# Segment scans of a four-layer graph network: two strands that meet in the middle, and the last phase in two passes

**Trace summary.** One profiled execution on the slowest core, in us unless ns is written; L12 is line 12 of the kernel. 1 busy time (PEld: TensorE's weight loads), 2 busy tenths in 40 slices (PEclk: granted clock), 3 DMA queues, 4 the chain that ended last, 5 costly groups with the idle time before them and its releaser, 6 DMA issues. The chain is left out here.

```text
span 5565.5 us, 55682 instructions
## 1 busy us (share of the span) xinstructions
PE 4178.9 (75%) x11431; PEld 1943.6 (35%) x11431; DVE 3751.1 (67%) x5706; ACT 2663.6 (48%) x3948; POOL 2547.0 (46%) x2763
## 2 busy tenths in 40 slices
PE   2988898887767677767878789777777787776553
PEld 1433343333323232323333334333333333334332
DVE  2666666667787877767868778666656666667553
ACT  1666666665555555554445455533344444441111
POOL 3633333207775555107647456333313322137776
PEclk8999999998889888889999999988888999887666
DMA  2111111111212121214435345222222322222220
GB/s 39 52 52 47 52 51 51 47 50 50 75 48 70 47 70 48 58 60 125 144 90 158 106 141 155 84 71 76 76 71 59 94 62 69 66 55 71 59 60 26
DMA packets 533044, 401.61 MB, mean 72 GB/s; under 512 B 359964, under 2 KB 362563, under 8 KB 532844
## 3 DMA queue, kind: packets, MB, share of 16 engines
q1 hardware_dynamic: 453620, 334.36, 19.7%
q0 software_dynamic: 76800, 64.99, 5.6%
q10 hardware_dynamic: 2444, 0.54, 0.0%
HBM read 229.96 MB, written 170.78 MB: 72 GB/s over the span
## 5 line engine op out<-in xcount | busy, mean ns | idle before, releaser
L1477 POOL DMA_INDIRECT rows<-table,gi x1000 | 979.5, 979 | 382.7 <-issue 280.0
L451 PE MATMUL PB<-R,mean_block 128*128 128x512 f32 x1776 | 935.0, 642 | 131.5 <-ACT R L676 116.3
L676 ACT ACTIVATE R<-PA,bcent 128x512 f32<-128x512 f32 x888 | 601.3, 686 | 800.0 <-PE PA L460 791.0
L678 ACT ACTIVATE R<-PB,eps 128x512 f32<-128x512 f32 x888 | 610.0, 687 | 343.4 <-PE PB L451 342.2
L1477 POOL DMA_INDIRECT rows<-in_x,gi x600 | 615.7, 1026 | 213.4 <-issue 171.3
L460 PE MATMUL PA<-Y,wcentred 128*128 128x512 f32 x888 | 494.1, 657 | 225.1 <-DVE Y L942 186.9
L905 DVE SCALAR_TENSOR_TENSOR X<-PA,bcent,R 128x512 f32<-128x512 f32 x444 | 325.9, 749 | 470.4 <-ACT R L678 460.3
L451 PEld LDWEIGHTS PB<-R,mean_block 128*128 128x128 f32 x1776 | 302.6, 198 | 747.2 <-issue 530.0
L1429 POOL COPY gi<-src_slot 128x8 int32 (+1 forms) x125 | 31.0, 248 | 1136.9 <-PE PA L437 572.0
L905 DVE SCALAR_TENSOR_TENSOR Z<-PA,bcent,R 128x512 f32<-128x512 f32 x444 | 331.6, 747 | 293.9 <-ACT R L678 292.2
L950 DVE SCALAR_TENSOR_TENSOR R<-PA,bias,R 128x512 f32<-128x512 f32 x296 | 218.4, 750 | 433.1 <-PE PA L484 301.0
(11 more groups left out here) (220 smaller groups left out, 7731.2 us busy)
## 6 DMA issues: line engine op xcount, KB each, us to landing
table<-rows_o SPq DMA_DIRECT2D x150, 256.0 KB
table<-rows_o SPq DMA_DIRECT2D x300, 128.0 KB
X<-state SPq DMA_DIRECT2D x125, 256.0 KB
SAME<-same_d SPq DMA_DIRECT2D x125, 256.0 KB
DEG<-inv_degree_d SPq DMA_DIRECT2D x100, 256.0 KB
rows<-in_x SPq DMA_DIRECT2D x98, 256.0 KB, 3.8
out<-rows_o SPq DMA_DIRECT2D x98, 256.0 KB, 2.3
state<-X SPq DMA_DIRECT2D x75, 256.0 KB, 2.0
```

What stands on the lines that cost most here:

```text
L451: mm(PB[b][:, :], mean_block[:, :], R[b][:, :], start=True, stop=True)\
L676: lambda b: fn(R[b][:, :], PA[b][:, :], ACT.Square, bias=bcent[:, c:c + 1]))
L678: lambda b: fn(R[b][:, :], PB[b][:, :], ACT.Abs_reciprocal_sqrt, bias=eps[:, :]))
L1477: g.indirect_dma_start(to[b][:, c * D:c * D + D], None, from_, column_of(gi[b], 8 * k + j))\
```

**Timings so far.**

| | before |
|---|---|
| time, median of 3 runs | 5568.16 us (5566.98 to 5570.61) |
| the profiled execution: its time, span | 5567.33 us, 5565.5 us |
| busy, share of the span | PE 75%, DVE 67%, ACT 48%, POOL 46% |
| granted TensorE clock, mean | 0.89 |
| first gather of `src`, of `d0` | 73.2 us, 1,237.9 us |
| 1,800 to 2,300 us (`d0`): PE, DVE, clock | 350 us, 398 us, 0.85 |
| 3,200 to 3,800 us (gated rounds): PE, DVE, clock | 488 us, 420 us, 0.93 |
| 5,000 to 5,250 us (`d6`): PE, DVE, POOL, clock | 167 us, 174 us, 183 us, 0.74 |
| 5,250 to 5,565 us (`d6`): PE, DVE, POOL, clock | 140 us, 154 us, 226 us, 0.65 |
| `d6`: first gather, first scan, end | 4,945.8 us, 4,988.4 us, 5,565.5 us |

**Task.**

```python
x = _layernorm(x + L0(x, ...)); x = _layernorm(x + L1(x, ...)); x = _layernorm(x + L2(x, ...))
...
    concat = jnp.concatenate([nodes[senders], nodes[receivers], edges], axis=-1)
    h = jax.nn.relu(concat @ W1 + b1)
    messages = h @ W2 + b2
    aggregated = jax.ops.segment_sum(messages, receivers, num_segments=n_nodes)
    aggregated = aggregated / jnp.maximum(degree, 1.0)[:, None]
    new_nodes = aggregated + (nodes @ Wn + bn)
```

**Patch.** The slots become two strands. The lower 64 partitions run through the first half of the slots forwards, the upper 64 through the second half backwards, so that a scan of a tile is one instruction on 128 partitions whose start value is a column of the tile before it. In the last tile the strands meet; if the segment of the two meeting slots is the same, a few one-column instructions join the halves. The upper strand's indices and edge attributes have to be had in reversed order: they are copied once, in DRAM, with a reversed access pattern. `d6` is split: `d6a` goes backwards for the destination's state, and makes the messages, which it stores; `d6b` goes forwards over them, scans and norms them, and scatters the rows.

```diff
-        ("d6", TE, ["turned_in", "src_in", "turned_edge", "edge_in", "next", "ends", "end_state", "end_degree",
-                    "hidden_mm", "hidden_relu0", "hidden_relu1", "message", "mean"] + by_row),
+        ("d6a", TE, ["turned_in", "src_in", "turned_edge", "edge_in", "end_state", "hidden_mm", "hidden_relu0",
+                     "hidden_relu1", "message", "message_in"]),
+        ("d6b", TE, ["mean"] + by_row),
...
+        same_d = dram("same_d", (TE * P, COLS + 1))
+        message_d = dram("message_d", (TE * P, COLS))
+        attr_back = {w: dram(f"attr_back{w}", (STRAND, w)) for w in (4, 16, 32)}
...
+            act.wait_ge(pad_put, 32)
+            nc.scalar.dma_start(back_pad[:, :], id_pad[:, SLOTS - STRAND:SLOTS + 1][:, ::-1],
+                                allow_slow_non_contiguous=True).then_inc(ids_back, 16)
+
+            def turn_back(w):
+
+                halves = lambda x: x.rearrange("r (k f) -> k r f", k=2)
+                nc.scalar.dma_start(halves(attr_back[w][PAD:STRAND, :]),
+                                    halves(a[f"edge_attr_{w}"][STRAND:E, :])[:, ::-1, :]).then_inc(reversed_in[w], 16)
+            turn_back(16)
...
-                scans = scan_base[ph][1]
                 last = COLS - 1 + shift
-                for h in range(H):
-                    r, other = slice(h * D, h * D + D), slice((1 - h) * D, (1 - h) * D + D)
-                    from_ = dst[(b - 1) % B] if h == 0 else dst[b]
-                    n = scan_place(ph, t, b, k) + h
-                    dve.wait_ge(scanned, t * (2 * scans) + (n + 1))
-                    v.tensor_copy(carry[r, :], from_[other, last:last + 1]).then_inc(carried, 1)
-                    dve.wait_ge(carried, t * (2 * scans) + (n + 1))
-                    v.tensor_tensor_scan(dst[b][r, shift:shift + COLS], decay[b][r, :], data(b)[r, :], carry[r, :],
-                                         op0, op1).then_inc(scanned, 1)
+                n = scan_place(ph, t, b, k)
+                dve.wait_ge(scanned, t * scan_base[ph][1] + (n + 1))
+                v.tensor_tensor_scan(dst[b][:, shift:shift + COLS], decay[b][:, 0:COLS], data(b)[:, :],
+                                     dst[(b - 1) % B][:, last:last + 1], op0, op1).then_inc(scanned, 1)
+
+            def seam_step(n, op):
+
+                op.then_inc(seamed, 1)
+                dve.wait_ge(seamed, n)
+
+            LO, HI = slice(0, D), slice(D, P)
+
+            def join(ph, b, k, dst, n):
+
+
+                dve.wait_ge(scanned, scan_place(ph, TE - 1, b, k) + (TE - 1) * scan_base[ph][1] + 2)
+                own = dst[b][LO, COLS - 1:COLS]
+                seam_step(n + 1, v.tensor_copy(other["agg"][:, :], dst[b][HI, COLS - 1:COLS]))
+                seam_step(n + 2, v.scalar_tensor_tensor(own, other["agg"][:, :], seam[LO, :], own, ALU.mult, ALU.add))
...
+                    v.tensor_tensor(SAME[b][LO, :], IDS[b][LO, 0:W1], IDS[b][LO, 1:W1 + 1], ALU.is_equal)
+                    v.tensor_tensor(SAME[b][HI, :], IDS[b][HI, 0:W1][:, ::-1], IDS[b][HI, 1:W1 + 1][:, ::-1],
+                                    ALU.is_equal).then_inc(S["same"], 1)
...
-                        for h in range(H):
-                            r, other = slice(h * D, h * D + D), slice((1 - h) * D, (1 - h) * D + D)
-                            from_ = MX[(b - 1) % B] if h == 0 else MX[b]
-                            last = v.tensor_copy(MX[b][r, 0:1], from_[other, COLS:COLS + 1])
-                        last.then_inc(S["max_before"], 1)
...
+            def d6a(t, bs):
+                for b in bs:
+                    wait_loaded(dve, "d6a", t, b)
+                    first = isinstance(t, int) and t + b == 0
+                    if first:
+                        v.memset(SAME[b][LO, COLS:COLS + 1], 0.0)
+                        v.memset(carry[LO, :], 0.0)
+                        v.tensor_copy(carry[HI, :], X[b][LO, COLS - 1:COLS]).then_inc(first_state, 1)
+                        dve.wait_ge(first_state, 1)
+                    v.scalar_tensor_tensor(X[b][:, :], SAME[b][:, 1:COLS + 1], 0.0, X[b][:, :], ALU.is_equal, ALU.mult)\
+                        .then_inc(S["end_state"], 1)
+                    wait(dve, "d6a", "end_state", t, b)
+                    n = scan_place("d6a", t, b, 0)
+                    dve.wait_ge(scanned, t * scan_base["d6a"][1] + (n + 1))
+                    v.tensor_tensor_scan(Y[b][:, ::-1], SAME[b][:, 1:COLS + 1][:, ::-1], X[b][:, ::-1],
+                                         carry[:, :] if first else Y[(b - 1) % B][:, 0:1],
                                          ALU.mult, ALU.add).then_inc(scanned, 1)
...
-            def d6(t, bs):
-                ends = MSG
-                for b in bs:
-                    wait_loaded(dve, "d6", t, b)
-                    v.tensor_tensor(ends[b][:, :], IDS[b][:, 1:COLS + 1], IDS[b][:, 2:COLS + 2], ALU.not_equal)\
-                        .then_inc(S["ends"], 1)
-                    v.tensor_tensor(SAME[b][:, :], IDS[b][:, 1:COLS + 1], IDS[b][:, 2:COLS + 2], ALU.is_equal)\
-                        .then_inc(S["next"], 1)
-                    wait(dve, "d6", "ends", t, b)
-                    v.tensor_tensor(X[b][:, :], X[b][:, :], ends[b][:, :], ALU.mult).then_inc(S["end_state"], 1)
-                    v.tensor_tensor(DEG[b][:, :], DEG[b][:, :], ends[b][:, :], ALU.mult).then_inc(S["end_degree"], 1)
-                    wait(dve, "d6", "next", t, b)
-                    wait(dve, "d6", "end_state", t, b)
-                    scan_back("d6", t, b, 0, Y, SAME, X)
-                    wait(dve, "d6", "end_degree", t, b)
-                    scan_back("d6", t, b, 1, rows2, SAME, DEG)
-                yield
-                yield
-                for b in bs:
-                    wait(dve, "d6", "message", t, b)
-                    scan_back("d6", t, b, 2, AGS, SAME, PA)
-                    wait_scans(dve, "d6", t, b, 3)
-                    v.tensor_tensor(AG[b][:, :], AGS[b][:, :], rows2[b][:, :], ALU.mult).then_inc(S["mean"], 1)
-                yield
+                yield
+                yield
+                yield
+            each_step(dve, "d6a", d6a, peel=True)
+
+            def d6b(t, bs):
+                for b in bs:
+                    wait_loaded(dve, "d6b", t, b)
+                    scan("d6b", t, b, 0, AGS, SAME, lambda b: MSG[b])
+                    if is_seam(t):
+                        join("d6b", b, 0, AGS, SEAM["d6b"] - 2)
+                    wait_scans(dve, "d6b", t, b, 1)
+                    v.tensor_tensor(AG[b][:, :], AGS[b][:, :], DEG[b][:, :], ALU.mult).then_inc(S["mean"], 1)
+                yield
+
                 def rows_free(b):
                     if not (isinstance(t, int) and t == 0):
                         dve.wait_ge(scattered[b], t * (4 * 8))
-                row_norm("d6", t, bs, 1, rows_free)
-                yield
-                yield
-            each_step(dve, "d6", d6, peel=True)
+                row_norm("d6b", t, bs, 1, rows_free)
+                yield
+            each_step(dve, "d6b", d6b, peel=True)
...
-            for name, src, off in (("dst_of", dst_pad, 1), ("dst_next", dst_pad, 2), ("dst_prev", dst_pad, 0),
-                                   ("src_of", src_pad, 0)):
-                v = src[off:off + SLOTS].rearrange("(g h p q) -> h p g q", h=H, p=P, q=Q)
-                for h in range(H):
-                    dma(ids[name][:, :].rearrange("p (g h q) -> p g h q", h=H, q=Q)[:, :, h, :], v[h]).then_inc(ids_in, 16)
             dma(ids["src_rows"][:, :].rearrange("p (g j) -> p g j", j=8),
-                src_pad[0:SLOTS].rearrange("(g p j) -> p g j", p=P, j=8)).then_inc(ids_in, 16)
+                src_pad[0:SLOTS].rearrange("(g p j) -> p g j", p=P, j=8)).then_inc(rows_in, 16)
+            for name, src, off in (("dst_of", dst_pad, 1), ("dst_after", dst_pad, 2), ("src_of", src_pad, 0)):
+                dma(ids_of_strand(name, 0), strand_of(src, off)).then_inc(ids_in, 16)
+            sp.wait_ge(zeroed, 2)
+            for w in attr_back:
+                dma(attr_back[w][0:PAD, :].rearrange("(p j) f -> p (j f)", j=5), zpad[:, 0:5 * w]).then_inc(zero_pad, 16)
             sp.wait_ge(zeroed, 1)
             for to, from_ in weight_loads[::2]:
                 dma(to, from_).then_inc(weights_in, 16)
 
             load_nodes(0)
+            sp.wait_ge(ids_back, 16)
+            for name, src, off in (("dst_of", dst_back, 0), ("dst_after", dst_back, 1), ("src_of", src_back, 1)):
+                dma(ids_of_strand(name, 1), strand_of(src, off)).then_inc(ids_in, 16)
...
+                for h, x in enumerate((attr, attr_back[w])):
+                    from_ = x[bass.ds(n * COLS, COLS), :].rearrange("(p q) f -> p q f", q=Q)
+                    dma(to[:, :, h, 0:w], from_).then_inc(loaded[b], 16)
...
-            def load_d6(t, bs):
+            def load_d6a(t, bs):
                 for b in bs:
                     n = reverse(t, b)
```

(153 more changed lines are left out.)

190 lines of the change are left out of this document (99 added, 91 removed).

**Forecast.** It took TensorE as busiest from `d0` to `d5`, waiting on a fixed order fed by VectorE's scans (VectorE itself busier in `d0`). Sum: 5568 - 290 - 60 + 30 = about 5250 us, range 5090 to 5400.

**Effect.** New time over old: 1.023, so slower.

The kernel takes 5700.64 us, median of 4 runs (5689.18 to 5703.81), against 5568.98 us before in the same comparison: 1.023 times the time, 95% interval 1.0218 to 1.0243. It is slower by about 132 us. The profiled execution spans 5696.7 us.

The account below looks back on a forecast made before the run.

Parts of the forecast that it names:

- some 60 us on 16 engines: At the start, VectorE waits for reversed ids: 25,602 four-byte elements take some 60 us on 16 engines; 25 us charged.
- The price of an element: In the reversed ids' copy, each four-byte element costs 0.039 us, from a queue's 453,620 packets at 19.7% of 16 engines' span.
- The rival for a slower kernel: Reversed ids' copy not spread over 16 engines: about 1,000 us before VectorE's first norm, time near 6150 us; chance slower 0.05.
- The scans: In `d0` to `d5`, 128 partitions take 1.28 us like 64; 275 scans and 550 copies go, 433 us of VectorE work.
- The term of the sum: `d0` to `d5`: two thirds of the 433 us of removed VectorE work comes off the time, estimated 290 us.
- TensorE's own work: In `d0` to `d5`, TensorE's own work of about 2,840 of 3,700 us stays.
- The last layer: `d6`, split into two passes, goes from about 600 us to about 540 us: 60 us less.
- about 540 us: `d6` after the split: passes near GpSimd's pace, `d6a` limited by TensorE's chain at a low clock; gathers and scatters stay.
- the seam: Where the strands meet, a few tiny instructions cost under 10 us; the sum adds 30 us along with the start.

**Why the prediction was wrong.**

**Main cause: the reversed copy of the ids.** 5250 us were predicted, from 5090 to 5400, and 5700.64 us measured. The upper strand's ids are copied in reversed order, 25,602 elements of four bytes, and VectorE can't start before they are there. This took 588 us, and VectorE's first id operation moved from 72 us to 632 us. The prediction charged 25 us for it. The step that failed was to divide the copy's work among all 16 DMA engines: "some 60 us on 16 engines"; and even of these 60 us it put only 25 into its sum, without a reason. The copy's access pattern is 2 rows of 12,801 elements. With the same number of elements arranged as rows of 100, 128 for each of the two kinds of ids, and then turned row by row, the copies of single elements landed after 157 us, VectorE started at 211 us, and the kernel took 5322.9 us, 0.956 times the time before. That is 378 us less than 5700.6 us, and 313 us less than the kernel without the attribute copy (5636.4 us, one run on the same chip, with 526 us for the ids); by either figure the shape of the copy turned a gain into a loss. The Trainium skill ("DMA: Bandwidth & Descriptors", section "Why a DMA increments its semaphore by 16 and not by 1") says that a DMA uses the largest number of engines up to 16 that divides the size of the slowest dimension on both sides: 2 for this copy, 16 for 128 rows. The two times agree with it in direction, 588 against 157 us; no run counts the engines.

**The price of an element was not far off.** The prediction took 0.039 us from the average over a queue. An estimate with that price, if each of the two rows is worked off one element after the other, is 12,801 times 0.039 = 499 us, against the 525 to 588 us measured. In 128 rows 25,600 elements took up to 157 us from issue to landing, not the 60 us that this price gives on 16 engines; other loads ran in that time and were held up by them (the weights came 57 us later than beside the two-row copy), so there the price of one element isn't measured.

**The rival for a slower kernel was right in kind.** It said that the copy might not be spread, take about 1,000 us, and give 6150 us. It took 588 us. It stood in the prediction with a chance of 0.05; the shape that decides it, two rows, was in the diff.

**The attribute copy had no part in it.** With the copy of the 16-wide attributes left out, the ids' copy took 526 us; with it in place, on the same chip, 525 us. Its issue held ScalarE for 578 us of the profiled execution, but ScalarE was free at 604 us, before the ids were there.

**The scans were right, and a little more than that.** A scan of 128 partitions takes 1.27 us, as assumed. 433 us of VectorE's work were to go from `d0` to `d5`, the phases from the attention to the gated rounds, and two thirds of it, 290 us, from the time. 428 us of work went, and 386 us of time: 150 in `d0` and 236 in `d1` to `d5`. With every forward scan made of two instructions again, these phases took 387 us longer and the kernel 6034.7 us. So nine tenths of the removed work came off the time, although VectorE was busy for only 67% of the span. The term of the sum was too small by 96 us. TensorE's idle time in these phases fell by 306 us, near the 290 us forecast; the wait of the gated rounds' products for their second scan alone fell from 182 to 26 us. What the prediction had wrong was that TensorE's own work would stay: the same 7,454 matmuls took 2,741 us instead of 2,822, 81 us less, at a granted clock of 0.93 instead of 0.90. With the scans in two instructions again they took 2,833 us at 0.90, although that kernel's start was idle too.

**The last layer gained nothing; 60 us were predicted.** Its time is 619.7 us before and 619.8 us after, because GpSimd paces it in both forms. GpSimd starts a gather every 1.25 us and a scatter every 1.28 us, eight each for a tile. Before, the 400 of them took 431 us and GpSimd stood idle before them for 154 us, 585 us together, of which it waited only 1 us for another engine; after, it was 409 and 153 us, 562 us, plus 36 us in which GpSimd waits between the last gather and the first row to scatter. In the kernel before, 158 us of this phase's scan work removed shortened it by only 33 us, most of it in GpSimd's own instructions: the mean gather fell from 1,086 to 997 ns. The step "about 540 us" was below what the prediction's own rows of gathers and scatters add up to (585 us), and it left out the wait between the passes.

**Left over.** `src`, the phase before `d0`, counted from VectorE's start, is 40 to 42 us shorter in every kernel that has the two strands. Rows had been gathered in the long wait, and the order of gathers and map writes was changed; neither was tested.

Together: 560 - 42 - 150 - 236 + 0 = +132 us, as the spans show (+131.2).

**A warning about the 5322.9 us.** With the ids in 128 rows the kernel falls into the predicted range, but by errors that cancel. Against the kernel before, the start is 139 us longer, where 30 us were charged for it and the seam; `d0` to `d5` are 351 us shorter instead of 290, `src` 42 us instead of none, and the last layer 3 us instead of 60.

**What to carry to other kernels.**

Read the access pattern of every new one-time copy before charging it: how many elements it breaks into, and how many outer rows it has. A copy of 100 KB that everything waits for cost more here than 386 us of gain in the main loops. Where an order has to be reversed, reverse inside many rows and turn the rows in a second copy; here that cut the loss at the start from 560 to 139 us, and not to nothing, since the copies of single elements still took 157 us and turning the rows and loading them 28 us more. Where an instruction on two halves of the partitions takes as long as on one, as this scan does, one instruction for both halves its work. Where other engines wait behind it in a fixed order that counted here for nine tenths; in the last layer, paced by another engine, for about a fifth. Which of the two a phase is can be read before any change: add up the pacing engine's own instructions and gaps, and look how long it waits for others.

**What the runs showed of the hardware.**

A VectorE scan of 512 fp32 columns takes 1.27 to 1.29 us on 64 and on 128 partitions alike, and 0.23 us with 8 columns.

Behind the two-row copy the next issue on ScalarE's queue lasted 578 us, and ScalarE ran nothing in that time. Of the two copies of 128 rows the second one's issue lasted 75 us, and that of the attribute copy behind them 58 us.

The same reversed copy of 25,602 elements took 588 us in one execution and 525 and 526 us in two others; no cause was found.

GpSimd's gathers of the last layer took 1,086 ns in the mean while VectorE was busy for 360 us of the phase, and 997 ns when it was busy for 203 us, with nearly the same median (947 and 944 ns): the difference lies in the longer ones. How VectorE's work lengthens them wasn't tested.
